# Slot columns and H beside the first products of a two-layer graph kernel, and where splits and relation weights stand around its second pass

**Trace summary.** One profiled execution on the slowest core, in us unless ns is written; L12 is line 12 of the kernel. 1 busy time (PEld: TensorE's weight loads), 2 busy tenths in 40 slices (PEclk: granted clock), 3 DMA queues, 4 the chain that ended last, 5 costly groups with the idle time before them and its releaser, 6 DMA issues.

```text
span 1947.3 us, 42943 instructions
## 1 busy us (share of the span) xinstructions
PE 1520.6 (78%) x16187; PEld 1121.5 (58%) x16187; DVE 1200.2 (62%) x3771; ACT 354.4 (18%) x820; POOL 1147.1 (59%) x1099
## 2 busy tenths in 40 slices
PE   3635999499588888948887887888788878887886
PEld 3633665255476766825665665566556656665664
DVE  7869996900789898563465555455554545465554
ACT  7053554000122222130000000000000010000000
POOL 1503003930477777027777777777777777777772
PEclk9976999799669998956787887787877887787887
DMA  4301300040211111023223222222223222222231
GB/s 115 86 11 54 133 28 15 0 181 31 62 47 48 46 50 47 9 63 79 80 80 81 78 80 78 80 79 79 79 81 79 79 79 79 80 80 81 79 80 35
DMA packets 65418, 133.03 MB, mean 68 GB/s; under 512 B 19891, under 2 KB 45478, under 8 KB 64055
## 3 DMA queue, kind: packets, MB, share of 16 engines
q0 software_dynamic: 47280, 99.19, 19.0%
q1 hardware_dynamic: 18052, 32.56, 5.0%
HBM read 114.44 MB, written 17.24 MB: 68 GB/s over the span
## 4 chain that ended last, share of the span: by engine, by line
POOL 29%; PE 28%; DVE 17%; issue 15%; DMA 7%; ACT 4%; DVEq 1%; POOLq 0%; SPq 0%; ACTq 0%
POOL arena L581 21%; PE bank L1628 8%; POOL H L557 7%; PE bank L1470 6%; DMA arena<-table_scratch,arena 4%; DVE oh_words L857 4%; DVE arena L1069 3%; PE bank L1648 3%; PE bank L1631 2%; ACT oh_words L1175 2%; PE bank L1474 2%; PE bank L1633 2%; PE bank L1444 1%; DVE H L384 1%; DMA H<-table_scratch,H 1%
## 5 line engine op out<-in xcount | busy, mean ns | idle before, releaser
L581 POOL DMA_INDIRECT arena<-table_scratch,arena x831 | 796.3, 958 | 267.3 <-issue 246.9
L1628 PE MATMUL bank<-arena 128*128 128x256 bf16 (+15 forms) x3369 | 595.6, 284 | 43.3 <-DMA arena<-table_scratch,arena 43.0
L1631 PE MATMUL bank<-arena 128*128 128x48 bf16 x2493 | 510.1, 226 | 0.0
L1628 PEld LDWEIGHTS bank<-arena 128*128 128x128 bf16 x3369 | 315.7, 111 | 127.7 <-DMA arena<-table_scratch,arena 55.1
L1044 DVE TENSOR_TENSOR arena<-arena 128x80 bf16<-128x80 bf16 (+1 forms) x342 | 86.3, 294 | 373.8 <-PE bank L1633 373.7
L1631 PEld LDWEIGHTS bank<-arena 128*128 128x128 bf16 x2493 | 279.2, 112 | 1.5
L1470 PE MATMUL bank<-arena,H 128*128 128x400 bf16 x1200 | 237.3, 344 | 26.6 <-DVE H L384 26.6
L557 POOL DMA_INDIRECT H<-table_scratch,H x196 | 211.0, 1077 | 64.8 <-issue 53.3
L1328 ACT COPY arena<-bank 128x512 f32<-128x512 f32 x98 | 59.0, 602 | 880.0 <-PE bank L1633 880.0
L1048 DVE TENSOR_SCALAR arena<-iota_h,arena 128x256 bf16<-128x256 int16 x831 | 180.7, 295 | 0.0
L1470 PEld LDWEIGHTS bank<-arena,H 128*128 128x128 bf16 x1200 | 110.3, 100 | 102.2 <-issue 20.5
(11 more groups left out here) (251 smaller groups left out, 1829.7 us busy)
## 6 DMA issues: line engine op xcount, KB each, us to landing
arena<-table_scratch,arena POOLq DMA_INDIRECT x831
spill_scratch<-arena SPq DMA_DIRECT2D x4, 2500.0 KB, 7.8
arena<-spill_scratch SPq DMA_DIRECT2D x4, 2500.0 KB, 8.7
H<-table_scratch,H POOLq DMA_INDIRECT x196
table_scratch<-H SPq DMA_DIRECT2D x5, 480.0 KB, 3.4
table_scratch<-H SPq DMA_DIRECT2D x1, 1600.0 KB, 7.1
out_dram<-arena SPq DMA_DIRECT2D x24, 64.0 KB
edge_scratch<-arena SPq DMA_DIRECT2D x1, 1160.2 KB
```

The costliest lines, as they stand in the source:

```text
L581: g.indirect_dma_start(ring[:, n, :], None, table3, bass.IndirectOffsetOnAxis(ap=idxs[:, n:n + 1], axis=0)).then_inc(landed[n // RJ], 16)
L1628: t_.matmul(bank[q % 2][:, (a0 - q * QD) * R:(a1 - q * QD) * R], row, seg[:, (a0 - d0) * R:(a1 - d0) * R], start=False, stop=False, skip_g ...
L1631: t_.matmul(bank[2][:, 0:3 * P].rearrange("p (k d) -> p k d", d=P)[:, :, d0:d0 + RD], row, tim, start=False, stop=False, skip_group_check= ...
```

**Timings so far.**

| what | before |
|---|---|
| median of 3 runs | 1948.9 us (1948.52 to 1953.03) |
| the profiled execution | 1949.09 us, span 1947.3 us |
| busy share of PE / DVE / POOL / ACT | 78% / 62% / 59% / 18% |
| mean granted clock of TensorE | 0.833 |
| the chain that ended last, by engine | POOL 29%, PE 28%, DVE 17%, issue 15% |

**Reference program.**

```python
h = relu(layernorm(x))
# layer 0: two graph convolutions, then a weighted sum over the edges
for W, b in ((W1, b1), (W2, b2)):            # relu after the first only
    h = segment_sum(((h * out_norm) @ W)[src], dst) * in_norm + b
x = x + segment_sum(h[src] * edge_weight1, dst)
h = relu(layernorm(x))
# layer 1: relational convolution (16 relations) and a time-weighted one
Wr  = einsum('rb,bio->rio', comp, basis)
agg = segment_sum(h[src], dst * 16 + edge_type) / count
w   = exp(-0.1 * (t.max() - t) / ((t.max() - t).max() + 1e-8)); w = w / (w.sum() + 1e-8)
xc  = einsum('nrd,rdo->no', agg, Wr) + h @ root + bias \
      + (segment_sum(h[src] * w, dst) / deg) @ tp_w + tp_b
x = x + layernorm(relu(xc)) * gamma + beta
```

**Patch.**

- After the packed edges are decoded, the matches are summed and the flag is set at once; the transposes and copies of the slot columns, and H of the first layer norm, move behind the flag. TensorE transposes the first four groups of slot columns ahead of its first products and the other eight after its fourth batch. ScalarE copies all slot columns ahead of its first take, and makes H in three portions between its first takes.
- VectorE splits all five pieces in the first pass, in three places between the one-hots (before: three pieces in one place, GpSimd the other two), and all five for the table of layer 1 (before: four, and GpSimd one).
- For the second and the third split ScalarE makes the first of the four operations (the bf16 copy of H), right after it has made H.
- GpSimd starts the relation weights when the second split is done, no longer when the basis has landed.
- In the second pass TensorE applies the first two groups together, piece of H by piece of H; the other six follow as before.
- GpSimd issues the reduction of the maximum of the edge times ahead of the 13 window gathers, no longer behind them.

```diff
-        def split(ch, e, t0, t1):
+        def split(ch, e, t0, t1, first):
             w, r = H[:, t0:t1, :], left[:, t0:t1, :]
-            ch.step(e.tensor_copy(H3[:, t0:t1, 0:F], w))
-            ch.here()
+            if first:
+                ch.step(e.tensor_copy(H3[:, t0:t1, 0:F], w))
+                ch.here()
             ch.step(e.tensor_tensor(r, w, H3[:, t0:t1, 0:F], ALU.subtract))
...
 # GpSimd
+            pool.wait_ge(s_twmax, 1)
+            g.partition_all_reduce(tw[0:EP, 2:4], tw[0:EP, 0:2], EP, RMAX).then_inc(s_twred, 1)
             pool.wait_ge(s_ixw, 1)
...
             for t in range(WT):
                 g.indirect_dma_start(win[:, t].rearrange("p c f -> p (c f)"), None, edge_dram,
                                      bass.IndirectOffsetOnAxis(ap=ixw[:, t:t + 1], axis=0)).then_inc(s_win, 16)
-            pool.wait_ge(s_twmax, 1)
-            g.partition_all_reduce(tw[0:EP, 2:4], tw[0:EP, 0:2], EP, RMAX).then_inc(s_twred, 1)
...
-                for i in (3, 4):
-                    pool.wait_ge(s_h, i + 1)
-                    split(early, g, i * TP, (i + 1) * TP).then_inc(s_h3q, 1)
+                pool.wait_ge(s_h3, 10)
                 relation_weights(Chain(pool, s_poolch))
...
-                pool.wait_ge(s_h, 2 * 5 + POOLS + 1)
-                split(Chain(pool, s_poolsplit), g, POOLS * TP, (POOLS + 1) * TP).then_inc(s_h3p, 1)
...
 # VectorE
-            def split_pieces(table):
-                chain = ch if table else Chain(dve, s_dvesplit0)
-                for i in range(5 if table else 3):
+            def split_pieces(chain, table, pieces):
+                for i in pieces:
                     dve.wait_ge(s_h, 5 * table + i + 1)
-                    split(chain, v, i * TP, (i + 1) * TP).then_inc(s_h3, 1)
+                    split(chain, v, i * TP, (i + 1) * TP, table == 0).then_inc(s_h3, 1)
...
-            dve.wait_ge(s_cols, 1)
...
             def fast_onehots():
-                first = GB // 4 - 1
-                for b0, b1 in ((0, first), (first, NBATCH // 4)):
+                dve.wait_ge(s_tpf, 4 + 2 * (-(-WT // 4)))
+                chain, first = Chain(dve, s_dvesplit0), GB // 4 - 1
+                for b0, b1, pieces in ((0, first, (0, 1)), (first, first + 1, (2, 3)), (first + 1, first + 2, (4,)),
+                                       (first + 2, NBATCH // 4, ())):
                     with dve.Fori(b0, b1) as b:
                         for k in range(2):
                             onehots_bf16(b * (2 * HB) + k * HB, k, b * 4 + (2 * k + 2))
-                    if b0 == 0:
-                        split_pieces(0)
+                    split_pieces(chain, 0, pieces)
...
                 if q == 0:
-                    split_pieces(1)
+                    split_pieces(ch, 1, range(5))
...
-            for i in range(5):
-                if i != POOLS:
-                    dve.wait_ge(s_h, 2 * 5 + i + 1)
-                    split(ch, v, i * TP, (i + 1) * TP).then_inc(s_h3, 1)
+            split_pieces(ch, 2, range(5))
...
 # ScalarE: the loops over t (H) and over the slot columns become functions
+            def normed(pieces):
+                for t in range(pieces[0] * TP, (pieces[-1] + 1) * TP):
+                    last = a.activation(H[:, t, :], xN[:, t, :], ACT.Relu, bias=lnbias[:, t:t + 1],
+                                        scale=lnscale[:, t:t + 1])
+                    if t % TP == TP - 1:
+                        last.then_inc(s_h, 1)
+            def slot_columns(u):
+                for to in (colR[:, :, 0], colR[:, :, 1], colR[:, :, 2], colR[:, :, 3], srcC, ew1R):
+                    for k0 in range(0, RK, 4):
...
+            def first_half(t):
+                act.wait_ge(s_relu, t + 1)
+                a.copy(H3[:, t % 5 * TP:(t % 5 + 1) * TP, 0:F], H[:, t % 5 * TP:(t % 5 + 1) * TP, :]).then_inc(s_h, 1)
...
+                    if q == 0:
+                        slot_columns(u)
+                        act.wait_ge(s_lnr, 1)
                     for g in range(groups):
                         for j in range(GB // 4):
                             if q != 1:
                                 take(q, g, j)
+                            if q == 0 and g == 0 and j < 3:
+                                normed(((0, 1), (2, 3), (4,))[j])
...
                         last = a.activation(H[:, t, :], H[:, t, :], ACT.Relu, scale=onorm[:, t:t + 1])
                         if t % TP == TP - 1:
-                            last.then_inc(s_h, 1)
+                            last.then_inc(s_relu, 1)
+                            first_half(t // TP)
...
 # TensorE: the transposes of the slot columns become a function, and the sum of the matches stands ahead of them
+            def slot_columns(u, groups):
+                tiles = [(of, k0) for of in (seg16, rel16, ew16, tyf16, srf16, run[:, :, 1].bitcast(F32))
+                         for k0 in range(0, RK, 4)]
+                for n in groups:
+                    of, k0 = tiles[n]
+                    pe.wait_ge(s_tpf, u + n + 1)
+                    for k in range(min(4, RK - k0)):
+                        to = bank[4 + (u + n) % 4][:, k * RP:(k + 1) * RP]
+                        mm = t_.transpose(to, of[:, (k0 + k) * P:(k0 + k + 1) * P], ident[0:RP, 0:RP])
+                    mm.then_inc(s_tps, 1)
+                if groups[-1] == len(tiles) - 1:
+                    pe.wait_ge(s_tpf, 4 + u + len(tiles))
...
+                    if q == 0:
+                        pe.wait_ge(s_cols16, 1)
+                        slot_columns(u, range(4))
+                    if q == 1:
+                        for i in range(5):
+                            for n in range(2):
+                                for hi in range(i * TP, (i + 1) * TP):
+                                    apply(q, n, hi)
                     for g in range(groups + 1):
                         for i in range(GB):
                             if g < groups and q != 1:
                                 build(q, g, i)
+                            if q == 0 and g == 0 and i == 3:
+                                slot_columns(u, range(4, 12))
...
-                            if g > 0 and not (q == 2 and g == ND):
+                            if g > (2 if q == 1 else 0) and not (q == 2 and g == ND):
                                 for hi in range(NT * max(i - 1, 0) // (GB - 1), NT * i // (GB - 1)):
                                     apply(q, g - 1, hi)
```

More of the change, by code:

```diff
@@ L47, in gnn_kernel @@
     assert NT % 5 == 0
-    POOLS = 1
     NLAST = N - (NT - 1) * P
@@ L339, in gnn_kernel @@
         v_landed = [sem(f"v_landed{i}") for i in range(VRING // RJ)]
-        s_poolsplit, s_poolsplit0, s_dvesplit0 = sem("poolsplit"), sem("poolsplit0"), sem("dvesplit0")
-        s_h3p, s_h3q = sem("h3p"), sem("h3q")
+        s_dvesplit0, s_relu = sem("dvesplit0"), sem("relu")
         s_hist, s_histps = sem("hist"), sem("histps")
@@ L442, in _ @@
                 for i in range(5):
-                    if i == POOLS:
-                        continue
-                    sp.wait_ge(s_h3, 8 + i + 1 - (i > POOLS))
+                    sp.wait_ge(s_h3, 10 + i + 1)
                     sp.dma_start(table3.rearrange("(t p) f -> p t f", p=P)[:, i * TP:(i + 1) * TP, :],
                                  H3[:, i * TP:(i + 1) * TP, :]).then_inc(s_table, 16)
-                sp.wait_ge(s_h3p, 1)
-                sp.dma_start(table3.rearrange("(t p) f -> p t f", p=P)[:, POOLS * TP:(POOLS + 1) * TP, :],
-                             H3[:, POOLS * TP:(POOLS + 1) * TP, :]).then_inc(s_table, 16)
                 sp.sem_inc(s_out, 16)
@@ L461, in _ @@
                 sp.wait_ge(s_cols, 1)
+                sp.wait_ge(s_cols16, 1)
                 for t, d in ((g_src, src), (g_dst, dst), (g_typ, etype), (g_ew, eweight),
@@ L533, in relation_weights @@
                     ch.here()
-            early = Chain(pool, s_poolsplit0)
             fast = is_fast(pool)
             with pool.If(fast == 1):
-                for i in (3, 4):
-                    pool.wait_ge(s_h, i + 1)
-                    split(early, g, i * TP, (i + 1) * TP).then_inc(s_h3q, 1)
+                pool.wait_ge(s_h3, 10)
                 relation_weights(Chain(pool, s_poolch))
@@ L592, in _ @@
                 pool.wait_ge(s_cols, 1)
+                pool.wait_ge(s_cols16, 1)
                 g.iota(g_iota.bitcast(I32), [[1, NPAD]], base=0, channel_multiplier=0).then_inc(g_init, 1)
@@ L899, in general_start @@
             def general_start():
+                dve.wait_ge(s_cols, 1)
                 dve.wait_ge(g_rows, 80)
@@ L971, in _ @@
                     if q == 1:
-                        dve.wait_ge(s_h3, 8)
+                        dve.wait_ge(s_h3, 10)
                     if q == 2:
@@ L976, in _ @@
                     if q == 0:
-                        dve.sem_inc(s_h3, 3)
+                        dve.sem_inc(s_h3, 5)
                         general_start()
@@ L1226, in _ @@
             fast = is_fast(act)
```

(28 more changed lines are left out.)

**Outcome.** The edit saved 2.3% of the run time.

The changed kernel takes 1905.9 us (median of 4 runs, 1900.1 to 1907.1) against 1948.7 us for the kernel before in the same comparison. The ratio is 0.977, with a 95% interval of 0.9755 to 0.979.

A forecast was written before the change was run, and what follows sets the result against it. The prediction saw the main loss in VectorE's split, slowed beside GpSimd's weights ahead of the second pass. Terms of minus 31.5, 4.5, 5.5 and about 1 us summed to minus 42.5: 1906 us, between 1896 and 1918.

The forecast's parts named there:

- main term: Second split and pass: with the weights started after the split, 107.5 us against 139, minus 31.5 us.
- four smaller terms: Reduction minus 5.5 us, head of first pass minus 4.5, end of third pass about 1 gained; layer 1 given no term.
- The two groups piece by piece: Second pass: 30 matmuls or 5.2 us per 2.5 us piece, so TensorE waits for the first piece only.
- The weights hidden behind the second pass: GpSimd's relation weights, 83 us before, start about 12 us into the second pass and end inside it.
- The reduction ahead of the window gathers: Preparation: the maximum reduction came 5.83 us after POOL was free and VectorE waited for it; minus 5.5 us.
- The head of the first pass: VectorE's 16.78 us wait goes, 10 us won; ScalarE's H costs 2.5, more split 3; minus 4.5 us.
- The end of the third pass: Where the table for layer 1 is made: a gain of about 1 us.
- Layer 1: The layer 1 stage after its table: the prediction's sum has no term for it.

**Why the prediction was right, and which of its terms were off.**

The forecast of 1906 us, from a sum of minus 42.5 us, met 1905.9 us. Its main term held in size and in its main cause, though it also credited a regrouping that turned out not to be needed; four smaller terms were off, and their errors nearly cancelled.

**The main cause: GpSimd and VectorE no longer work side by side on the split.** The forecast read this from VectorE's split operations, 2.19 us on average beside the relation weights and 0.82 us alone, and gave the second split and pass minus 31.5 us; they came out 32.3 us shorter. TensorE needs each piece of the split: it made only 62 matmuls in the 45 us of the slow one, and in the changed kernel it waited 2.98 us once and then made all 600 in 104.3 us. Moving the weights behind the split in the kernel before, with nothing else changed, shortened that stretch by 31.1 us and the kernel from 1945.0 to 1912.0 us. Putting them back beside the split in the changed kernel lengthened it by 19.4 us, and the kernel to 1920.9 us, 20 us above the 1901 us that its ratio to the kernel before gives in the same comparison. The trace shows how. These are GpSimd and VectorE in the kernel before, merged in order of time, with TensorE's lines left out:

```profile
352.92 4.10 POOL L530 TENSOR_TENSOR oh_words<-oh_words,compb 128x2048 f32<-128x2048 f32 x1
353.45 0.81 DVE L378 CAST H<-H 128x640 bf16<-128x640 f32 x1
...
354.29 3.42 DVE L380 TENSOR_TENSOR aggT<-H 128x640 f32<-128x640 f32 x1
...
357.10 4.96 POOL L532 TENSOR_TENSOR Wr<-Wr,oh_words 128x2048 f32<-128x2048 f32 x1
...
357.73 0.82 DVE L382 CAST H<-aggT 128x640 bf16<-128x640 f32 x1
...
358.59 4.15 DVE L384 TENSOR_TENSOR H<-aggT,H 128x640 bf16<-128x640 f32 x1
362.13 4.10 POOL L530 TENSOR_TENSOR oh_words<-oh_words,compb 128x2048 f32<-128x2048 f32 x1
```

Each subtraction of VectorE ends about 0.7 us after one of GpSimd's operations has ended (357.71 after 357.02, 362.74 after 362.06): it gets through once per operation of GpSimd, so a piece of the split takes as long as two of these, 9.2 us instead of the 3.3 us it takes with the weights moved. GpSimd's operations grow from 3.64 and 4.51 us to 4.10 and 4.96. The casts, with one input, run in 0.80 to 0.82 us throughout. The Trainium skill's page "SBUF — State Buffer", section "Who interferes with whom", states that a VectorE instruction with two inputs in SBUF contends with a GpSimd instruction that reads SBUF, and that one with a single input, outside the two-port modes, does not; these rows agree: the subtractions, with two inputs, take 3.42 and 4.15 us beside GpSimd and 0.82 us alone, the cast 0.81 us beside it.

**The two groups piece by piece: credited, and not needed.** The forecast said that TensorE waits only for the first piece because two groups give it 5.2 us of work per piece. Its 105 us for the 600 matmuls was right, the reason was not: with one group at a time TensorE ran the same 600 matmuls in 104.1 us (104.3 with two), since 15 matmuls of 0.174 us, 2.6 us, already cover a piece that comes every 2.5 us. The pair of groups and ScalarE's share hide 12.9 us only where the weights still slow the split (138.9 against 151.8 us); with the weights moved they are worth 1.1 us (120.7 against 119.6), about as much as this stretch varies between profiles in which it is the same (118.6 to 119.6). The remedies overlap, and the first leaves the others next to nothing.

**The weights hidden behind the second pass: right.** They were forecast to end inside the pass, and ran from 343.3 to 421.7 us, 78 us and alone, in a pass that ends at 437.8.

**The reduction ahead of the window gathers: right cause, size off.** Forecast minus 5.5 us, measured minus 8.2. The step that failed took the 5.83 us for which GpSimd stood idle ahead of the reduction; the price is the wait of the engine that needs the result, and VectorE had waited 8.54 us. Why GpSimd stood idle there is not shown. With the reduction alone put back behind the gathers, the bias of the first layer norm came 8.0 us later and the kernel took 1908.6 us, about 8 us more.

**The head of the first pass: right cause, size off by 2 us.** Forecast minus 4.5 us, measured minus 6.5. VectorE's wait of 16.78 us went. Given back were 7.92 us in three waits for TensorE's blocks (6.69 us of it in two where TensorE waits for ScalarE, 1.23 us in one where TensorE itself is late, at a granted clock of 0.54), and 3.1 us for five pieces of split at 3.3 us instead of three that took 13.4 us beside GpSimd; this leaves 5.7 us, and the rest is some 0.7 us of small waits behind the old split that are gone. The estimate had put 10 us where 16.78 less 7.92 is 8.9, had charged 2.5 us for ScalarE's H again, though that cost lies in the first two waits, and had 3 us for the split. This term was read from the two traces alone; no run undid it.

**The end of the third pass, where the table for layer 1 is made: forecast 1 us less, measured 0.8 us more.** VectorE's split did get shorter, and the table's store landed 19.3 us behind the second layer norm's bias instead of 23.2. But the forecast gave about 1 us without saying what else the gathers wait for. ScalarE now makes five copies of 0.72 us ahead of its 25 copies of the transposes and of the gather indices, these end at 820.5 us where the table is there at 815.6, and the gathers wait for them. With the first operation given back to VectorE the gathers started 22.9 us behind the bias instead of 25.1 (24.3 in the kernel before), read from one execution. A wait that ended second became the last.

**Layer 1: forecast unchanged, 2.4 us longer in the profiled pair.** No cause is claimed: in the seven profiles of this study this stage takes 1077.4 to 1082.2 us, in no order with what was changed, and the third pass 355.2 to 357.9 us. That 1906 met 1905.9 so closely is thus partly luck: the preparation and the first pass won 4.7 us more than forecast, the table and layer 1 lost 4.2 us more.

**What to carry to other kernels.**

Before two streams are overlapped on VectorE and GpSimd, look at one operation of each with and without the other: here operations with two SBUF inputs went from 0.82 to about 4 us, and one wait that moved GpSimd's work into a stretch where VectorE idles was worth 31 of 43 us. Of several remedies for one wait, try each alone: behind the first, the two others were worth 1 us. Price a late result by the idle time of its consumer, not of its producer, and after shortening one of two inputs look at which of them now comes last.

**What the runs showed of the hardware.**

In these traces the side that loses is not always VectorE. At the head of the first pass in the kernel before, GpSimd's own split met VectorE's one-hots, which follow each other without a gap; one subtraction of GpSimd took 9.77 us, where the same operation took 1.39 us a little later:

```profile
151.49 9.77 POOL L380 TENSOR_TENSOR aggT<-H 128x640 f32<-128x640 f32 x1 [7.60 <-issue]
...
165.33 1.39 POOL L380 TENSOR_TENSOR aggT<-H 128x640 f32<-128x640 f32 x1
```

It ended at 161.26 us, behind four pairs of one-hots and just after VectorE's first cast (159.92 to 160.73 us). The kernel before with only the relation weights moved, which has the same stretch, shows it again with 10.31 us. So VectorE's subtractions were held up for one operation of GpSimd each, and this one of GpSimd for as long as VectorE's one-hots, with two inputs each, stood back to back.

The low clock outlasts the wait: behind the split of the kernel before, in which TensorE had about 60 matmuls in 45 us at a mean granted clock of 0.68, the next 9.6 us, busy throughout, still ran at 0.70, with 40 matmuls, where with the weights moved 56 were made in 9.4 us at 1.00. A mean of 0.70 lies between TensorE's two levels, 1.2 and 2.4 GHz; 1.00 is the upper one. Nor does it take a slow split: in the changed kernel TensorE ran at 1.00 ahead of the second pass, waited 2.98 us for the first piece, and then made 14 matmuls in 4.5 us at 0.50, the lower level, before the clock rose. So the pass pays for its one wait twice.
